# A two-layer graph network on one core: one-hot columns and direction numbers read from PSUM, one-byte keys, comparisons spread over the sort

**Profiler page.** One profiled execution on the slowest core, in us unless ns is written; L12 is line 12 of the kernel. 1 busy time (PEld: TensorE's weight loads), 2 busy tenths in 40 slices (PEclk: granted clock), 3 DMA queues, 4 the chain that ended last, 5 costly groups with the idle time before them and its releaser, 6 DMA issues. The chain is left out here.

```text
span 3098.7 us, 62924 instructions
## 1 busy us (share of the span) xinstructions
PE 2613.8 (84%) x11284; PEld 1569.2 (51%) x11284; DVE 2594.6 (84%) x6057; ACT 1715.2 (55%) x5224; POOL 1725.4 (56%) x1675
## 2 busy tenths in 40 slices
PE   3468888899889988897667776999999999999986
PEld 1234444455444444475666663444444444444446
DVE  6079999899999999646867746999999999999975
ACT  3423333333333333222343436888888888888854
POOL 0067777777777777401000007777777777777730
PEclk9999999999999999856899988999999999999995
DMA  9956666666665555601898983333333333333340
GB/s 245 318 97 98 101 99 98 97 97 98 97 97 99 98 99 96 58 0 49 222 241 226 246 240 90 88 88 88 88 88 88 88 88 88 88 88 88 86 38 26
DMA packets 628723, 349.73 MB, mean 113 GB/s; under 512 B 437795, under 2 KB 567490, under 8 KB 628281
## 3 DMA queue, kind: packets, MB, share of 16 engines
q0 software_dynamic: 85808, 191.51, 28.6%
q1 hardware_dynamic: 320800, 74.69, 14.0%
q10 hardware_dynamic: 222048, 82.76, 10.7%
HBM read 269.80 MB, written 138.18 MB: 132 GB/s over the span
## 5 line engine op out<-in xcount | busy, mean ns | idle before, releaser
L618 PE MATMUL pa<-msg,hot 128*125 128x449 f32 (+1 forms) x3328 | 1429.4, 573 | 173.0 <-DVE msg L1269 115.5
L575 POOL DMA_INDIRECT ring<-table,ring x832 | 855.0, 1028 | 385.8 <-issue 221.3
L618 PEld LDWEIGHTS pa<-msg,hot 128*125 128x125 f32 x3328 | 600.2, 190 | 821.1 <-issue 678.2
L903 ACT ACTIVATE gsh<-ring 128x160 f32<-128x160 f32 x832 | 287.7, 416 | 523.2 <-DMA ring<-table,ring 422.5
L605 POOL DMA_INDIRECT ring<-rows,idx x416 | 427.3, 1027 | 187.4 <-issue 187.4
L1199 DVE TENSOR_TENSOR acc<-acc,pa 125x449 f32 (+1 forms) x832 | 520.3, 625 | 8.3 <-PE pa L618 7.8
L605 POOL DMA_INDIRECT x_all<-rows,idx x416 | 427.9, 1029 | 126.8 <-issue 126.2
L618 PE MATMUL pw<-fc,hT 64*128 64x192 f32 (+1 forms) x3328 | 430.4, 357 | 0.0
L913 ACT ACTIVATE gsh<-x_all 128x160 f32<-128x160 f32 x1248 | 408.4, 420 | 0.1
L913 ACT ACTIVATE gsh<-ring 128x160 f32<-128x160 f32 x1248 | 408.3, 420 | 0.0
L618 PE MATMUL pw<-x_all,hot 125*128 x1664 | 285.0, 327 | 111.2 <-issue 49.4
(11 more groups left out here) (234 smaller groups left out, 3234.5 us busy)
## 6 DMA issues: line engine op xcount, KB each, us to landing
rows<-msg ACTq DMA_DIRECT2D x208, 320.0 KB, 5.3
keyb<-keyD SPq DMA_DIRECT2D x104, 256.0 KB, 4.6
ordE<-in_edge_attr POOLq DMA_DIRECT2D x1, 19880.0 KB, 120.7
rows<-ordE SPq DMA_DIRECT2D x208, 64.0 KB
rows<-ordE ACTq DMA_DIRECT2D x208, 64.0 KB
ring<-table,ring POOLq DMA_INDIRECT x832
ring<-ord SPq DMA_DIRECT2D x416, 16.0 KB
ring<-ordM SPq DMA_DIRECT2D x416, 10.0 KB
```

The source lines that it names most:

```text
L575: pool.indirect_dma_start(gath[:, u % SL, t * F:(t + 1) * F], None, table, bass.IndirectOffsetOnAxis(ap=src_t, axis=0)).then_inc(gathered[ ...
L618: return nc.tensor.matmul(o, l, r, start=start, stop=stop)
L903: last = nc.scalar.activation(x_sh0[:, b2, t, :], gath[:, u2 % SL, t * F:(t + 1) * F], ACT.Copy, scale=rowsM[:, u2, t * META:t * META + 1])
```

**Timings so far.**

- Time, median of 3: 3085.99 us
- Profiled execution: 3100.35 us, span 3098.7 us
- Busy, share of the span: PE 84%, DVE 84%, POOL 56%, ACT 55%
- Gathers in loop 0 (L575 POOL): 832, mean 1028 ns
- Gathers in loop 1 (L605 POOL): 832, means 1027 and 1029 ns
- Key loads `keyb<-keyD`: 104 of 256 KB
- Stores `rows<-msg`: 208 of 320 KB

**Task.**

```python
# layer 0 (e0, e1: node features gathered at src; w0..w3: weights of the edge)
mid0 = w0 * e0 * sh0
mid1 = w3 * einsum('eum,em->eu', e1, sh1) / sqrt(3)
mid2 = w1[:, :, None] * e0[:, :, None] * sh1[:, None, :]
mid3 = w2[:, :, None] * e1 * sh0[:, :, None]
# their means over dst, three small products, x = layernorm(x + ...)
...
# layer 1 (xs, xv: features gathered at dst)
out0a = w0 * xs
out0b = w3 * (einsum('emi,ei->em', xv, sh1) / sqrt(3))
out1a = (w1 * xs)[:, :, None] * sh1[:, None, :]
out1b = w2[:, :, None] * xv
out1c = w4[:, :, None] * cross(xv, sh1[:, None, :]) / sqrt(2)
agg = segment_sum(concatenate([out0a, out0b, out1a, out1b, out1c]), src) / 32
# two small products, gates, x = layernorm(x + ...)
```

**Patch.** The column numbers that `hot` is compared with are laid into free columns of `pw` ahead of each loop, and `hot` is made 512 wide instead of 500, from PSUM. In layer 0 ScalarE copies each step's direction numbers into `pw`, and VectorE waits for that copy. The two subtractions that make the node's place in the block become one. Keys for `place` become bytes, made by VectorE instead of ScalarE. `sort_schedule` spreads `place` so that 8 instead of 27 follow the sort.

```diff
-        keyD = nc.dram_tensor("keyD", (7 * TILE, TILE), BF16).ap()
+        keyD = nc.dram_tensor("keyD", (7 * TILE, TILE), U8).ap()
...
-        keyb = sb("keyb", [128, 3, KR * STEP], BF16)
+        keyb = sb("keyb", [128, 3, KR * STEP], U8)
+        part1 = sb("part1", [128, 1])
...
-        hot = hot_all[:, :, 0:T * BN].rearrange("p b (t n) -> p b t n", t=T)
+        hot = hot_all[:, :, :].rearrange("p b (t n) -> p b t n", t=T)
...
+        def iota_ps(k, b):
+            n = fc2[k].shape[1]
+            return pw[:, b, 0:TILE // (PW - n), n:PW]
+
+        def sh_ps(b):
+            return pw[:, b, 2, 192:192 + T * 3].rearrange("p (t m) -> p t m", m=3)
...
         def sort_schedule(stage, turn, place):
-            n, s = 0, 0
+            n, s, turns_ = 0, 0, 0
...
                         place(s)
                         place(s + 1)
-                        s += 2
+                        s, turns_ = s + 2, turns_ + 1
                     stage(level, j, n)
                     n += 1
-                    place(s)
-                    s += 1
+                    while s < 2 * turns_ + n * (NSTEP[0] - 36) // 153:
+                        place(s)
+                        s += 1
...
# ScalarE, edge_loop
+                    s3 = s - 3
+                    if k == 0 and is_step(s3):
+                        act.wait_ge(weighted[0], s3 + 1)
+                        nc.scalar.copy(sh_ps((u + 1) % 2), rowsM[:, (u - 3) % UN, :].rearrange("p (t w) -> p t w", t=T)[:, :, 1:4]).then_inc(sh_in, 1)
...
-            act.wait_ge(s_keyt, 1)
-            for c in range(2):
-                w = min(4 * TILE, 7 * TILE - c * 4 * TILE)
-                last = nc.scalar.copy(keyrow[:, c * 4 * TILE:c * 4 * TILE + w], banks[:, c, 0, 0:w])
-            last.then_inc(s_keyrow, 1)
...
# VectorE
+            def lay_iota(k):
+                for b in range(2):
+                    to = iota_ps(k, b)
+                    last = cp(to, iota[:, 0:TILE].rearrange("p (a c) -> p a c", c=to.shape[2]))
+                last.then_inc(s_lay, 1)
...
-                            sh = R[:, :, 1:4].unsqueeze(3)
+                            sh = sh_ps(b).unsqueeze(3)
...
-                        n = T // PARTS[k]
-                        for h in range(PARTS[k]):
-                            klh = kl_bulk[:, bass.ds(s * T + h * n, n)] if k == 0 else kl[:, h * n:h * n + n]
-                            last = ts(klh, key[:, h * n:h * n + n],
-                                      blk125[k][:, bass.ds(s * PARTS[k] + h, 1)], None, ALU.subtract)
-                        last.then_inc(P, 1)
+                        kls = kl_bulk[:, bass.ds(s * T, T)] if k == 0 else kl[:, :]
+                        of = blk125[k][:, bass.ds(s * PARTS[k], PARTS[k])].unsqueeze(2).to_broadcast([128, PARTS[k], T // PARTS[k]])
+                        tt(kls.rearrange("p (h n) -> p h n", h=PARTS[k]), key.rearrange("p (h n) -> p h n", h=PARTS[k]), of, ALU.subtract).then_inc(P, 1)
+
+                        def one_hot():
+                            i_ps = iota_ps(k, b)
+                            a, c = i_ps.shape[1:]
+                            tt(hot[:, b, :, :].rearrange("p t (a c) -> p t a c", c=c), i_ps.unsqueeze(1).to_broadcast([128, T, a, c]),
+                               kls.unsqueeze(2).unsqueeze(3).to_broadcast([128, T, a, c]), ALU.is_equal).then_inc(P, 1)
...
                             dve.wait_ge(scaled[0], s + 1)
+                            dve.wait_ge(sh_in, s + 1)
...
-                            tt(hot[:, b, :, :], iota[:, 0:BN].unsqueeze(1).to_broadcast([128, T, BN]),
-                               kl_bulk[:, bass.ds(s * T, T)].unsqueeze(2).to_broadcast([128, T, BN]), ALU.is_equal).then_inc(P, 1)
+                            one_hot()
...
+            def narrow_keys():
+
+                dve.wait_ge(s_keyt, 1)
+                wide_ = hot_all[:, :, :].rearrange("p b w -> p (b w)")
+                ts(part1[:, :], part[:, :], 1.0, None, ALU.add)
+                for c in range(2):
+                    w = min(4 * TILE, 7 * TILE - c * 4 * TILE)
+                    last = ts(wide_[:, c * 4 * TILE:c * 4 * TILE + w], banks[:, c, 0, 0:w], -1.0, 1.0, ALU.max, ALU.add)
+                last.then_inc(s_keyt, 1)
+                dve.wait_ge(s_keyt, 2)
+                ts(keyrow, wide_[:, 0:7 * TILE], 255.0, None, ALU.min).then_inc(s_keyrow, 1)
...
-                ts(hot_all[:, b, :], keys_s, part[:, 0:1], None, ALU.is_equal).then_inc(hot_made, 1)
+                ts(hot_all[:, b, :], keys_s, part1[:, 0:1], None, ALU.is_equal).then_inc(hot_made, 1)
...
             dve.wait_ge(s_clear, 2)
+            dve.wait_ge(x_out, NSTEP[0])
+            lay_iota(1)
             edge_loop(1)
```

More of the change, by code:

```diff
@@ L7 @@
 I32 = mybir.dt.int32
-BF16 = mybir.dt.bfloat16
+U8 = mybir.dt.uint8
 ALU = mybir.AluOpType
@@ L286, in gnn_kernel @@
         s_keyt = sem("s_keyt")
+        s_lay = sem("s_lay")
+        sh_in = sem("sh_in")
         s_keyrow = sem("s_keyrow")
@@ L724, in body @@
                             for t in range(h * n, h * n + n):
-                                last = mm(pa[0:BN, h if PARTS[k] == 2 else b3, 0:mw], hot[:, b3, t, :], msg[:, b3, t, 0:mw],
+                                last = mm(pa[0:BN, h if PARTS[k] == 2 else b3, 0:mw], hot[:, b3, t, 0:BN], msg[:, b3, t, 0:mw],
                                           start=(t == h * n), stop=(t == h * n + n - 1))
@@ L775, in _ @@
             pe.wait_ge(s_ev[0], 3 * NB)
+            pe.wait_ge(s_lay, 1)
             edge_loop(0)
@@ L808, in _ @@
             sort_schedule(lambda level, j, n: None, turn, place)
+            pe.wait_ge(s_lay, 2)
             edge_loop(1)
@@ L915, in body @@
                             last.then_inc(scaled[1], 1)
-                turns(act, k, body, 2)
+                turns(act, k, body, 3 if k == 0 else 2)
             for k, w in enumerate((Wl1_1, Wsc1, W_nl1, W_skip1)):
@@ L1281, in body @@
                             after(1)
-                            tt(hot[:, b, :, :], iota[:, 0:BN].unsqueeze(1).to_broadcast([128, T, BN]),
-                               kl[:, :].unsqueeze(2).to_broadcast([128, T, BN]), ALU.is_equal).then_inc(P, 1)
+                            one_hot()
                             tt(A4[:, :, 0:2, :], comps(224, 2), comps(96, 2), ALU.subtract).then_inc(P, 1)
@@ L1324, in scaled_out @@
                 return ts(xn[:, j, :], y[:, j, :], mv[:, j, 0:1], small[:, 7, j:j + 1], ALU.subtract, ALU.mult)
+            def narrow_keys():
[8 more added lines that the diff above has]
+                ts(keyrow, wide_[:, 0:7 * TILE], 255.0, None, ALU.min).then_inc(s_keyrow, 1)
             def stage_sums(g):
+                if isinstance(g, int) and g == 1:
+                    narrow_keys()
                 if not before(g, 1):
@@ L1421, in _ @@
             link(nc.vector.memset(msg[:, :, :, CNT:CNT + 1], 1.0))
+            dve.wait_ge(s_kron, 1)
+            lay_iota(0)
             edge_loop(0)
```

**Predicted.** Loop 0 was taken as bound by GpSimd's gathers, loop 1 by VectorE, with the sort between them. Gains of 48 + 25 + 45 less 5 us made 113, so 2973 us from 3086, range 2915 to 3030.

**After the run.** Run time went down by 3.2%.

The change makes the kernel faster: 2989.09 us (median of four runs, 2984.17 to 2992.82) against 3085.94 us, a ratio of 0.968 with a 95% interval of 0.9658 to 0.9703. The forecast was 2973 us. The profiled execution after has a span of 2989.7 us (time 2991.34), that of before 3098.7 us (time 3100.35).

A forecast was written before the change was run, and what follows sets the result against it.

The forecast's parts named there:

- 48 us forecast from gathers without stretching: Loop 0: gathers no longer stretched by VectorE operations reading two SBUF tiles; up to 66 us possible, 48 us counted.
- a part kept back for the new subtraction: Loop 0: 48 us counted instead of 66 us, because the new subtraction still reads two tiles.
- the whole 66 us: Loop 0: upper limit of the gain if stretched gathers collide with VectorE operations reading two SBUF tiles.
- Which of the three operands: Loop 0: the change takes three VectorE operations on two SBUF tiles out of each step, together up to 66 us.
- 25 us forecast because VectorE is its bound: Loop 1: one of two key subtractions goes, about 0.13 us a step, less 0.01 for the wider one-hot; 25 us.
- 45 us forecast from smaller key loads and fewer placements left at the end: Sort: one-byte keys halve a DMA queue and fewer placements remain for the end; 45 us gained.
- the shorter tail: After the sort: placing goes on 53 us after the permutation is made; fewer placements left there, within the 45 us.
- 5 us for filling PSUM and narrowing keys: Filling PSUM and the two-step narrowing of the keys: a cost of some 5 us.
- The way to a slower kernel: Loop 0: waiting for ScalarE's copy adds 0.4 us a step (83 us), gathers and sort gain nothing: 3144 us; slower 0.05.
- One-byte comparisons: Sort: comparing one-byte keys may be slower; in the slower case this eats the sort's gain.

**Why the prediction was right, and where it was off.**

**The main cause of the gain is GpSimd's gathers in loop 0, which VectorE's reads from SBUF no longer hold up.** Before, the mean gather took 1028 ns and a step of four 5.33 us; after, 947 ns and 5.01 us, and loop 0 went from 1109.3 to 1056.1 us. With the direction and column numbers read from SBUF again, and all else as in the change, the gathers went back to 1020 ns, loop 0 to 1109.4 us and the ratio to the kernel before from 0.968 to 0.983. The timelines of the kernel before show the collision itself. VectorE:

```profile
712.25 0.67 DVE L1262 TENSOR_TENSOR hot<-iota,gsh 128x500 f32<-128x500 f32 x1
712.84 0.54 DVE L1264 TENSOR_TENSOR msg<-gsh,pw 128x384 f32<-128x384 f32 x1
713.30 0.95 DVE L1266 TENSOR_TENSOR msg<-tq,ring 128x768 f32<-128x768 f32 x1
```

and GpSimd in the same stretch:

```profile
712.04 0.95 POOL L575 DMA_INDIRECT ring<-table,ring  x1 [0.30 <-issue]
713.29 1.78 POOL L575 DMA_INDIRECT ring<-table,ring  x1 [0.30 <-issue]
715.37 0.95 POOL L575 DMA_INDIRECT ring<-table,ring  x1 [0.30 <-DVE msg L1269]
```

The gather that starts together with the product of two SBUF tiles (`tq` and the directions in `ring`) takes 0.83 us longer, nearly that product's 0.95 us. The one before it starts 0.21 us ahead of the one-hot (`iota` and `gsh`, two SBUF tiles as well) and is not stretched: what counts is what runs when a gather starts. From 200 to 1280 us this holds throughout. Of 810 gathers there, 216 took over 0.98 us, and every one of these started while one of the three operations on two SBUF tiles ran (`ta`, the one-hot, the product) or at most 0.03 us before it. The more of that operation was left, the longer the gather: 1.0 us with 0.17 us left, 1.78 us with 0.95 us left. After the change none of 805 gathers from 200 to 1200 us took over 0.96 us. The Trainium skill, SBUF — State Buffer, section "Who interferes with whom", says that of a VectorE instruction with two SBUF inputs and a GpSimd one that reads SBUF, the second to issue waits for the first. The traces agree for gathers (1.78 against 0.95 us); that VectorE waits for a gather, they hardly show (the product takes 949 ns on average before and 944 after, the longest one-hot before 737 ns against a median of 667).

**Point by point.**

- *Loop 0, 48 us forecast from gathers without stretching, with a part kept back for the new subtraction.* Right: 53.2 us. The part kept back was not needed: the new subtraction lasts 0.15 us, and the mean gather came down to 947 ns. In the steady part of the loop the gain was the whole 66 us (208 steps at 5.33 against 5.01). What is missing of it is mostly a stall in which loop 0 now ends, while before its last gathers followed one another at 0.30 us. The longer of the two waits is for a row load (GpSimd, timeline after):

```profile
1206.98 0.94 POOL L586 DMA_INDIRECT ring<-table,ring  x1 [4.70 <-DVE hot L1271]
...
1226.94 0.94 POOL L586 DMA_INDIRECT ring<-table,ring  x1 [15.26 <-DMA ring<-ordM]
```

  From 1212 to 1228 us the DMA engines are 81% busy at 48 GB/s, against 66% at 103 GB/s in the middle of the loop. Why the transfers are slow there was not tried.
- *Which of the three operands.* The forecast treated them alike. Putting back the directions alone, which leaves two operations on two SBUF tiles in a step, cost 47.8 us of loop 0; the one-hot's columns add 5.5 us by one trace of each kernel, and nothing by the times (ratios 0.984 and 0.983).
- *Loop 1, 25 us forecast because VectorE is its bound.* The mechanism was right and the size low: 36.5 us. The pair of subtractions held VectorE for 0.26 us, and half of it (0.13) was taken off; but the operation behind the merged one starts 0.07 us after it, so 0.19 us went, less 0.01 for the wider one-hot: 0.18 x 208 = 37. With two subtractions put back, loop 1 took 1113.6 us against 1114.2 before, and loop 0 stayed at 1056.0: VectorE sets loop 1's pace and not loop 0's. (By its time that kernel was about 26 us behind the change, so the size is less certain than the cause.) GpSimd looks like a bound here too, with 0.30 us between gathers all along, before and after. But one gather in four, always one that starts during `ta`, is stretched until the four fill VectorE's step. Before, VectorE and GpSimd:

```profile
2400.24 0.41 DVE L1285 TENSOR_TENSOR ta<-gsh 128x256 f32<-128x256 f32 x1
```
```profile
2400.41 1.28 POOL L605 DMA_INDIRECT x_all<-rows,idx  x1 [0.30 <-issue]
```

  After:

```profile
2404.23 0.41 DVE L1305 TENSOR_TENSOR ta<-gsh 128x256 f32<-128x256 f32 x1
```
```profile
2404.36 1.10 POOL L616 DMA_INDIRECT x_all<-rows,idx  x1 [0.30 <-issue]
```

  The stretch shrank by 0.18 us, which is what VectorE's step lost.
- *The sort, 45 us forecast from smaller key loads and fewer placements left at the end.* This is the term that failed. From first to last placement the traces show 18.9 us less, and with the old order of placements and two-byte keys both put back the kernel was about 17 us behind the change. The DMA queue of the key loads (packets, MB, share of 16 engines), from first to last placement, was in the kernel before

```profile
q1 hardware_dynamic: 15696, 26.49, 29.8%
```

  and in the kernel after

```profile
q1 hardware_dynamic: 15552, 13.25, 21.0%
```

  Half the bytes go in nearly as many packets, and the queue's time fell by a third and not by half: 29.8% of 411 us is 123 us, 21.0% of 392 us is 82 us. The other queue, the stores, did not change (57% and 58%). Fewer placements were left: from the start of the permutation's last operation to the last placement 52.9 us became 16.2. But the sort itself, with more placements in it, took 378 instead of 360 us (1390.2 to 1768.4, 1442.0 to 1802.4). The work moved from behind the sort into it, where it costs no less: before, a placement took 1.99 us in the sort (180 in 358 us, counted from the first) and 1.89 us behind it (28 in 52.9 us); after, 1.90 us (198 in 376 us) and 1.6 us (10 in 16.2 us). So the shorter tail that the forecast counted as a gain was none; the 18.9 us are 0.09 us on each of 208 placements. What sets their pace stays open. With the old order alone put back the ratio was 0.9684, with two-byte keys alone 0.9704, with both 0.9736; the change has 0.968. Which of the two edits brought the gain stays open.
- *5 us for filling PSUM and narrowing keys.* About nothing: the stretches between the loops and the placements changed by +1.9 and -1.4 us.
- *The way to a slower kernel, a ScalarE copy behind the matmuls in each step.* VectorE does wait for that copy, 85 us in loop 0. But it waited 82 us for scaled rows before, and gathers pace the loop, so the wait replaced one instead of adding to it. One-byte comparisons were not slower (median 480 ns both).

The sum 48 + 25 + 45 - 5 = 113 came near 97 with two terms low and one more than twice too high. Both loops' mechanisms were right; that the sum came so close is in part luck, as its errors offset each other (16.7 us too little in the loops, 26.1 us too much in the sort).

**What to carry to other kernels.**

Look for the engine that issues back to back with only its fixed gap, even at 77% busy: it can be the bound of a loop whose other engines are over 90% busy, as in loop 0. It need not be: in loop 1 GpSimd looked the same (77% busy, 0.30 us between gathers) and only followed VectorE. What told them apart was VectorE's idle time (busy 922 us of 1000 in loop 0, 997 in loop 1) and work put back: 0.19 us a step more for VectorE lengthened loop 1 and not loop 0. When single instructions of that engine are stretched, lay its timeline beside the other engine's and see what was running when a stretched one started; moving one operand to another memory can be worth more than removing an instruction (53 us in loop 0, 37 us in loop 1). Where a stage has several near-limits (here stores, key loads, the sort's own operations and turns), moving work from behind it into it can return little: before the change a placement took 1.99 us in the sort and 1.89 us behind it. Halving the bytes while keeping the packets did not halve the queue's time (123 to 82 us).

**What was not expected of the hardware.**

- GpSimd can fall into step with VectorE without a wait for a semaphore. The stretched gathers in loop 1 are an effect of VectorE's pace: mean 984 ns when its step is 5.16 us, 1027 ns when it is 5.35, with the same one-hot from PSUM. In loop 0 they are the cause (1.25 against 1.33 us from gather to gather).
- Behind a VectorE operation of four columns with two tensor operands the next one started after 0.07 us; two of two columns with a scalar per partition took 0.26 us together, 0.13 us each.
- A comparison of 512 one-byte keys takes as long as one of two-byte keys: 482 and 481 ns on average.
- Reading one of two operands from PSUM instead of SBUF did not lengthen VectorE's operations: 944 against 949 ns for 768 columns, and 542 against 546 ns for 384.
